# One test for narrow targets per engine, with the network written out in each path

**Profile.** The page is one execution under the profiler, slowest core; times in us unless marked ns, Lnnn a source line. Parts: engine busy times, 40 slices in busy tenths (PEclk is TensorE's granted clock), DMA queues, the critical chain, the costliest instruction groups (busy, mean ns, idle before and its releaser), DMA issues.

```text
span 2992.8 us, 79206 instructions
## 1 busy us (share of the span) xinstructions
PE 2566.3 (86%) x26124; PEld 2178.0 (73%) x26125; DVE 2266.1 (76%) x5453; ACT 1820.1 (61%) x3904; POOL 1545.0 (52%) x1710
## 2 busy tenths in 40 slices
PE   0759999996999999995768889898886699999995
PEld 0649999993788888885338888898885566666662
DVE  8876666664777777773558888888885699999995
ACT  0027777761455555540337777777773699999990
POOL 0017777771667777770026666666661144444440
PEclk9979999997999999997989999999997799999998
DMA  4013211111222211110871111111112122222220
GB/s 161 0 28 82 48 37 37 37 31 45 49 45 47 47 33 33 30 25 10 349 300 37 33 36 33 36 33 36 32 32 74 68 95 92 93 95 91 91 74 4
DMA packets 126910, 191.45 MB, mean 64 GB/s; under 512 B 44660, under 2 KB 103500, under 8 KB 123128
## 3 DMA queue, kind: packets, MB, share of 16 engines
q1 hardware_dynamic: 85176, 176.32, 18.2%
q0 software_dynamic: 41664, 14.30, 4.9%
HBM read 141.04 MB, written 49.47 MB: 64 GB/s over the span
## 4 chain that ended last, share of the span: by engine, by line
DVE 32%; PE 26%; issue 17%; POOL 9%; DMA 8%; ACT 5%; DVEq 3%; ACTq 0%; SPq 0%; POOLq 0%
PE acc L1692 14%; POOL rows L687 9%; DVE edge_keys L1563 7%; PE acc L1672 7%; DMA rows<-x_table,gather_row 4%; DVE big L1584 4%; DVE rows L1125 3%; DMA t_table<-big 3%; DVE big L1602 2%; ACT L784 2%; DVE big L1137 2%; DVE moving L1177 1%; PE acc L1874 1%; PE acc L1850 1%; DVE big L1046 1%
## 5 line engine op out<-in xcount | busy, mean ns | idle before, releaser
L1692 PE MATMUL acc<-big 128*128 128x144 bf16 (+1 forms) x10044 | 908.9, 254 | 133.4 <-DVE big L1050 95.5
L1692 PEld LDWEIGHTS acc<-big 128*128 128x128 bf16 x10044 | 796.1, 103 | 226.2 <-issue 98.9
L749 ACT ACTIVATE node_work<-count,edge_keys 128x128 bf16<-128x128 f32 x2418 | 725.6, 387 | 35.4 <-PE acc L1672 15.6
L687 POOL DMA_INDIRECT rows<-t_table,gather_row x496 | 477.1, 962 | 257.3 <-issue 130.0
L1672 PE MATMUL acc<-select,hot_lane 128*128 128x32 f32 (+2 forms) x4836 | 573.0, 277 | 22.5 <-DVE select L1255 21.9
L1672 PEld LDWEIGHTS acc<-select,hot_lane 128*128 128x128 f32 x4836 | 562.3, 194 | 29.3 <-issue 27.5
L687 POOL DMA_INDIRECT rows<-h_table,src_node x434 | 448.4, 1033 | 214.0 <-issue 120.6
L755 ACT ACTIVATE hot_lane<-node_work 128x1664 f32<-128x1664 bf16 x186 | 296.0, 1591 | 420.7 <-PE acc L1672 418.5
L687 POOL DMA_INDIRECT rows<-x_table,gather_row x372 | 358.4, 964 | 270.8 <-DMA x_table<-xc 157.8
L1672 PE MATMUL acc<-big,edge_keys 128*128 128x400 bf16 x2418 | 430.6, 333 | 21.7 <-DVE edge_keys L1563 21.6
L1090 DVE TENSOR_TENSOR big<-acc,hot_window 128x432 f32<-128x432 f32 (+2 forms) x496 | 295.4, 604 | 186.5 <-PE acc L1692 159.4
(11 more groups left out here) (339 smaller groups left out, 3112.7 us busy)
## 6 DMA issues: line engine op xcount, KB each, us to landing
t_table<-big SPq DMA_DIRECT2D x25, 1840.0 KB, 6.5
hot_lane<-near_rows SPq DMA_DIRECT2D x62, 416.0 KB, 3.5
hot_lane<-window_rows SPq DMA_DIRECT2D x62, 416.0 KB, 3.5
big<-lane_rows SPq DMA_DIRECT2D x62, 224.0 KB
big<-lane_rows SPq DMA_DIRECT2D x62, 192.0 KB, 3.2
big<-lane_rows SPq DMA_DIRECT2D x62, 160.0 KB
big<-rel_rows SPq DMA_DIRECT2D x62, 160.0 KB
rows<-t_table,gather_row POOLq DMA_INDIRECT x496
```

The source lines that it names most:

```text
L687: nc.gpsimd.indirect_dma_start(out=rows[:, s, k, 0:dim], out_offset=None, in_=table, in_offset=bass.IndirectOffsetOnAxis(ap=row[:, t:t + 1 ...
L749: last = nc.scalar.activation(lane_far[:, k * P:(k + 1) * P], count[:, 0:P], ACT.Abs, scale=-1.0, bias=dst_key[:, bass.ds(g * G + k, 1)])
L1692: last = M.matmul(to[:, k - k0, :], hot_T[ph][s][c][:, k * P:(k + 1) * P], x_part[ph][i][:, c * XW[ph]:(c + 1) * XW[ph]], start=(c == 0 an ...
```

**Old kernel.**

| what | before |
|---|---|
| time, median of 3 runs | 2996.43 us |
| time of the profiled execution | 2994.64 us |
| span of the profile | 2992.8 us |
| PE (TensorE) busy | 2566.3 us (86%) |
| DVE (VectorE) busy | 2266.1 us (76%) |
| ACT (ScalarE) busy | 1820.1 us (61%) |
| POOL (GpSimd) busy | 1545.0 us (52%) |
| share of the chain that ended last: DVE, PE, issue | 32%, 26%, 17% |
| instructions | 79206 |

**Computes.**

```python
x = _layernorm(x + L0(x, edge_index, edge_attr_16))          # mean of edge features by target
x = _layernorm(x + L1(x, edge_index, edge_type_8, ...))      # two relational layers: 16 -> 32 -> 16, 8 relations
x = _layernorm(x + L2(x, deg_isqrt, ..., edge_type_230))     # hyperbolic layer, 230 relations
x = _layernorm(x + L3(x, edge_attr_8, ...))                  # tensor product, silu, sum by source
...
def _rgcn_layer(x, src, dst, edge_type, W, root, bias):      # L1, called twice
    out = x @ root + bias
    x_src = x[src]
    for r in range(W.shape[0]):
        mask = (edge_type == r).astype(x.dtype)
        s = jax.ops.segment_sum(x_src * mask[:, None], dst, num_segments=x.shape[0])
        cnt = jax.ops.segment_sum(mask, dst, num_segments=x.shape[0])
        agg = s / jnp.clip(cnt, 1.0)[:, None]
        out = out + agg @ W[r]
    return out
```

**Modification.** The tests at the single sweeps are gone. On each of the two engines one `If`/`Else` stands ahead of the first sweep, and the whole rest of the engine's program is written out twice, once with `near_path` true and once false. What used to stand between the sweeps is indented into the function `network(near_path)` and otherwise unchanged. On TensorE the matmuls that clear the accumulators for "l0" (`clear(BANKS_B0)`) stood ahead of the first test and now stand behind it. Cut to its core, without the lines that are only indented:

```diff
-            def messages(ph):
-                with dve.If(narrow):
-                    messages_of(ph, True) if ph != "l0" else near_first()
-                with dve.Else():
-                    messages_of(ph, False) if ph != "l0" else wide_first()
...
-            dve.wait_ge(s_attr16, 16)
-            dve.wait_ge(s_lstored, 64)
-            messages("l0")
+            def network(near_path):
+                dve.wait_ge(s_attr16, 16)
+                dve.wait_ge(s_lstored, 64)
+                near_first() if near_path else wide_first()
...
-            messages("l1a")
+                messages_of("l1a", near_path)
...
-            messages("l1b")
+                messages_of("l1b", near_path)
...
-            def rest_of_network(near_path):
                 messages_of("l2", near_path)
...
             with dve.If(narrow):
-                rest_of_network(True)
+                network(True)
             steps[0], asked[0], posed[0] = counted
             with dve.Else():
-                rest_of_network(False)
+                network(False)
...
-            def scatter_first():
+            def scatter_first(near_path):
...
                 clear(BANKS_B0)
-                with pe.If(narrow):
+                if near_path:
                     pe.load(first, first_off0[0:1, 0:1, :])
                     pairs(pe, near_group, tail=2)
-                with pe.Else():
+                else:
                     pairs(pe, wide_group)
                 close(s_summed)
 
-            def scatter(ph, near_path=None):
+            def scatter(ph, near_path):
...
-                if near_path is not None:
-                    sweep(near_group if near_path else all_blocks_group)
-                    return
-                with pe.If(narrow):
-                    sweep(near_group)
-                with pe.Else():
-                    sweep(all_blocks_group)
+                sweep(near_group if near_path else all_blocks_group)
...
-            scatter_first()
+            def network(near_path):
+                scatter_first(near_path)
...
-            scatter("l1a")
+                scatter("l1a", near_path)
...
-            scatter("l1b")
+                scatter("l1b", near_path)
...
-            def rest_of_network(near_path):
                 pe.wait_ge(s_xpart, 3)
                 pe.wait_ge(s_wsel, 1)
                 scatter("l2", near_path)
...
             with pe.If(narrow):
-                rest_of_network(True)
+                network(True)
             turn[0] = counted
             with pe.Else():
-                rest_of_network(False)
+                network(False)
```

More of the change, by code:

```diff
@@ L1401, in _ @@
-            V.reciprocal(inv_rel[:, :, :], inv_rel[:, :, :]).then_inc(s_inv, 1)
-            dve.wait_ge(s_inv, 1)
-            V.memset(tick[:, :], 0.0).then_inc(s_sumread, 1)
-            messages("l1a")
[L1407 to L1425, removed]
@@ L1426, in _ @@
-            dve.wait_ge(s_hin, 16)
-            split_features("l1b", h_in)
-            messages("l1b")
[L1429 to L1483, removed]
@@ L1484, in _ @@
-            windows(dve, evacuate)
-            dve.wait_ge(s_ev_v, 4 * NW)
-            link(V.tensor_tensor(na[:, :, :], loopv[:, :, :], loopv[:, :, :], ALU.mult))
-            link(V.reduce_sum(s_["a"][:, :], na[:, :, :], AX_X))
-            to_act(V.tensor_scalar(s_["b"][:, :], s_["a"][:, :], MIN_NORM, None, ALU.max))
-            to_act(V.memset(tick[:, :], 0.0))
-            link(V.reciprocal(s_["c"][:, :], s_["c"][:, :]))
-            link(V.tensor_tensor(s_["c"][:, :], s_["c"][:, :], s_["d"][:, :], ALU.mult))
@@ L1493, in _, with mean_of, evacuate @@
-            link(V.tensor_tensor(loopv[:, :, :], loopv[:, :, :], bc(s_["c"], D), ALU.mult))
-            V.memset(tick[:, :], 0.0).then_inc(s_sumread, 1)
-            def rest_of_network(near_path):
+            def network(near_path):
+                dve.wait_ge(s_attr16, 16)
+                dve.wait_ge(s_lstored, 64)
+                near_first() if near_path else wide_first()
+                dve.wait_ge(s_summed, 1)
+                link(V.tensor_copy(sums_0.rearrange("p (k b) f -> p k (b f)", k=BANKS_B0),
+                                   acc_bank[0:BN0, 0:BANKS_B0, 0:BANK_B0 * F0]))
+                firsts_0 = sums_0.rearrange("p (k b) f -> p k b f", k=BANKS_B0)[:, 1:, 0, :]
+                to_tensor(V.tensor_tensor(firsts_0, firsts_0,
+                                          acc_bank[0:BN0, 0:BANKS_B0 - 1, BANK_B0 * F0:(BANK_B0 + 1) * F0], ALU.add))
+                counts = counts_ps.rearrange("p (w r) -> p w r", r=R1)
+                link(V.reduce_sum(deg[:, :], counts, AX_X))
+                to_act(V.tensor_scalar(s_["f"][:, :], deg[:, :], 1.0, None, ALU.max))
+                link(V.reciprocal(s_["h"][:, :], s_["f"][:, :]))
+                link(V.tensor_tensor(na[:, :, :], misc[:, 0:NW * D].rearrange("p (w d) -> p w d", d=D), bc(s_["h"], D), ALU.mult))
+                link(V.tensor_tensor(nb[:, :, :], na[:, :, :], xin[:, :, :], ALU.add))
+                link(V.reciprocal(s_["g"][:, :], s_["g"][:, :]))
+                link(V.tensor_tensor(s_["f"][:, :], s_["g"][:, :], deg[:, :], ALU.mult))
+                link(V.tensor_scalar(s_["f"][:, :], s_["f"][:, :], EPS, None, ALU.add))
+                link(V.reciprocal(s_["f"][:, :], s_["f"][:, :]))
+                link(V.tensor_tensor(w_node[:, :], s_["g"][:, :], s_["f"][:, :], ALU.mult))
+                layer_norm(nb[:, :, :])
+                V.memset(tick[:, :], 0.0).then_inc(s_table, 1)
+                split_features("l1a", xc)
+                link(V.tensor_scalar(inv_rel[:, :, :], counts, 1.0, None, ALU.max))
+                V.reciprocal(inv_rel[:, :, :], inv_rel[:, :, :]).then_inc(s_inv, 1)
+                dve.wait_ge(s_inv, 1)
+                V.memset(tick[:, :], 0.0).then_inc(s_sumread, 1)
+                messages_of("l1a", near_path)
+                by_half = [slice(j * NB_HALF, (j + 1) * NB_HALF) for j in range(2)]
+                def mean_of(j, d):
+                    to = totals_b[:, by_half[j], 0:d]
+                    give(V.tensor_tensor(to, to, inv_key[:, by_half[j]][:, :, None].to_broadcast([P, NB_HALF, d]), ALU.mult))
+                to_tensor(V.memset(tick[:, :], 0.0))
+                link(V.tensor_copy(inv_key[:, :], misc[:, 0:NB]))
+                mean_of(0, D)
+                give(V.tensor_copy(x_blkT, acc[:, 6 * BANK:6 * BANK + 4 * NB_HALF].rearrange("p (c b) -> p c b", b=NB_HALF)))
+                mean_of(1, D)
+                split_weights()
+                for j in range(2):
+                    taken()
+                    V.tensor_scalar(h_b[:, j, :], acc[0:NB_HALF, j * BANK:(j + 1) * BANK], 0.0, None, ALU.max).then_inc(s_h, 1)
+                for j in range(2):
+                    taken()
+                    give(V.tensor_copy(h_bT[:, 4 * j:4 * j + 4, :],
+                                       acc[:, (2 + j) * BANK:(2 + j) * BANK + 4 * NB_HALF].rearrange("p (c b) -> p c b", b=NB_HALF)))
+                dve.wait_ge(s_hin, 16)
+                split_features("l1b", h_in)
+                messages_of("l1b", near_path)
+                V.scalar_tensor_tensor(gather_row[:, :], src_row[:, :], float(R2), rel230_f[:, :], ALU.mult, ALU.add
+                                       ).then_inc(s_index, 1)
+                mean_of(0, H1)
+                mean_of(1, H1)
+                split_relations()
+                for j in range(2):
+                    taken()
+                    V.tensor_copy(x_blk[:, j, :], acc[0:NB_HALF, j * BANK:j * BANK + BN * D]).then_inc(s_y, 1)
+                dve.wait_ge(s_yin, 16)
+                link(V.tensor_tensor(nb[:, :, :], nb[:, :, :], xc[:, :, :], ALU.add))
+                layer_norm(nb[:, :, :])
+                link(V.tensor_tensor(na[:, :, :], xc[:, :, :], xc[:, :, :], ALU.mult))
+                link(V.reduce_sum(s_["a"][:, :], na[:, :, :], AX_X))
+                to_act(V.tensor_scalar(s_["b"][:, :], s_["a"][:, :], MIN_NORM, None, ALU.max))
+                link(V.tensor_scalar(s_["d"][:, :], s_["c"][:, :], 1.0 - BALL_EPS, -1.0 + BALL_EPS, ALU.min, ALU.max))
+                link(V.tensor_scalar(s_["e"][:, :], s_["d"][:, :], 1.0, None, ALU.add))
+                link(V.tensor_scalar(s_["a"][:, :], s_["d"][:, :], -1.0, 1.0, ALU.mult, ALU.add))
+                link(V.reciprocal(s_["a"][:, :], s_["a"][:, :]))
+                to_act(V.tensor_tensor(s_["f"][:, :], s_["e"][:, :], s_["a"][:, :], ALU.mult))
+                link(V.reciprocal(s_["h"][:, :], s_["c"][:, :]))
+                link(V.scalar_tensor_tensor(s_["e"][:, :], s_["g"][:, :], 0.5, s_["h"][:, :], ALU.mult, ALU.mult))
+                link(V.tensor_tensor(s_["f"][:, :], s_["d"][:, :], s_["d"][:, :], ALU.mult))
+                link(V.tensor_scalar(s_["a"][:, :], s_["f"][:, :], 1.0 / 13, 1.0 / 11, ALU.mult, ALU.add))
+                for k in (9, 7, 5, 3, 1):
```

(192 more changed lines are left out.)

**Forecast.** Single-instruction order at the seams, not any engine's rate, sets the time there. Seams save 11.4 us, tests perhaps tenths more, the start costs 0.5 to 1: about 10.8 us off 2996.43 gives 2985.6 us, range 2981.5 to 2989.5.

**Effect.** The kernel needs nearly the same time, 0.3% less.

The kernel after the change takes 2987.92 us (median of 9 runs, 2985.38 to 2989.6), against 2996.58 us before (9 runs, 2995.28 to 2998.7). The ratio is 0.997 with a 95% interval from 0.996 to 0.998: 8.7 us less. The profiled execution took 2989.52 us, its span is 2987.6 us.

What follows compares the result with a forecast made beforehand.

Steps and rivals of the forecast that it cites:

- The cause it named: Between the first sweeps: unexplained stretches of 2.52, 6.45 and 3.31 us are jumps over the wide-target bodies and will vanish.
- First seam: Behind the first sweep: removing the jump over the wide body takes 2.4 us of the 2.52 us stretch off.
- Second seam: Behind the second sweep: VectorE idles 5.87 us ahead of the tick releasing TensorE; some 5.8 us come off.
- Third seam: Behind the third sweep: 3.2 us come off, with TensorE's own jump hidden under VectorE's next work.
- The start: Before the first sweep: TensorE's test, formerly taken during the clearing matmuls, now precedes them and delays the sweep 0.5 to 1 us.
- The step that failed: In the sweeps, 2,600 us of loops: instructions and waits stay the same, and nothing else should fill the gaps.
- The sum of the prediction: Whole kernel: 11.4 us off at three seams, perhaps tenths more from tests, less the later start; net about 10.8 us.
- The rival of the prediction: Three sweeps, roughly 90 double passes: code placement costs 0.2 us each, 18 us, ending about 3004 us; slower had chance 0.03.

Runs made afterwards that it cites:

- the second traces: Kernel before and kernel after the change, each run once more unchanged for a second trace; 2996.85 us (ratio 0.9998) and 2989.77 us (ratio 0.9975).

**Why the prediction was right, and where it was not.**

The prediction was 2985.6 us (2981.5 to 2989.5), faster; measured were 2987.92 us, 8.7 us less than before. The cause it named is the one the runs show: after the body for narrow targets, each engine jumped over the body for wide targets, and the first instruction behind the jump waited for its code. With those jumps gone, the idle stretches of 2.52, 6.45 and 3.31 us at the three seams between the first four sweeps fell to 0, 1.01 and 0.02 us, and the seams became 12.1 us shorter in all.

- **First seam, between "l0" and "l1a": 2.4 us forecast, 2.9 measured.** It was TensorE's jump: with VectorE's program alone changed, TensorE's idle time there stayed (2.98 us), and with TensorE's alone changed the seam was shorter by 2.5 us. The term was a little small because the closing matmuls ran faster too, 0.43 us in place of 0.81, when they followed at once.
- **Second seam, between "l1a" and "l1b": 5.8 us forecast, 5.9 measured.** This is the largest part of the gain, and it was VectorE's jump: it idled 5.87 us before its tick, the write of one element that releases TensorE; with VectorE's program alone changed all of it went, and with TensorE's alone changed 6.01 us stayed. About half was not the jump's own, which the prediction did not see. With the jumps kept and the 1848 KB of weights sent about 4 us later, the idle time was 2.92 us: the packets with VectorE's next code had stood behind the weights.
- **Third seam, between "l1b" and "l2": 3.2 us forecast, 3.3 measured**, again VectorE's. The 272 KB transfer beside it added at most 0.3 us: with it sent later, VectorE idled 3.12 us in place of 3.40 and 3.29 in two traces before.
- **The start: 0.5 to 1 us later forecast.** The test ahead of the clearing matmuls costs 0.15 us, by the kernel with the clearing put back ahead of it. The sweep started later by more (0.45 and 0.61 us counted from VectorE's tick, in two traces each), since the clearing itself took 7.30 and 7.50 us in place of 6.83 and 7.19. But that time varies from 6.61 to 7.43 us where the clearing comes first, so it is not shown that the change made it longer. That the forecast size came true was luck.
- **The step that failed: "the sweeps themselves keep their instructions and waits", so that nothing is given back.** Seams and test make 12.0 us, and 8.2 to 8.7 arrived. The sum of the prediction, 10.8 us, was nearer only by luck, because it put the seams too low and the test too high. Three stretches are longer in each of the five traces in which one or both programs were changed than in any of the three in which neither was.
  - The sweep "l1a", from its third group on, took 462.6 to 463.7 us and then 464.6 to 468.1. It is paced by GpSimd's 372 gathers, which make up 54% of the chain of waits there. They were busy for 358.5 and 357.3 us before and 358.9 and 360.9 after.
  - The sweep "l2" took 928.3 to 928.5 us and then 929.2 to 930.1.
  - The serial stretch behind "l2", from VectorE's last L1150 to the third L1602 (its next long stage), took 81.1 to 81.3 us and then 83.4 to 83.8. Its matmuls ran more slowly. The 56 of L1915 took 10.7 and 10.8 us before and 12.3 twice after; the mean granted clock in the 26 us around them was 0.63 of 2.4 GHz before and 0.57 after, so more of the stretch fell on the lower level, 1.2 GHz.

The end of the kernel gives about 1 us back in turn. In the traces the losses weigh more than in the medians: the spans of the two pairs of traces differ by 5.2 and 6.4 us only.

What makes these stretches longer is open. It is not chance alone, as the eight traces show, and not the mere shift in time: with the weights sent later the end of "l2" came 3.0 us earlier, and "l2" and the stretch behind it took as long as before; with VectorE's program alone changed it came 2.7 us earlier, and both were longer. Whether it is where the code lies or how the matmuls ahead of the stretch fall was not taken apart, and the longer gathers were not either. The rival of the prediction, 0.2 us more in each double pass of the loops, is not what happened: the last 564 us of the sweep "l1b" are the same within about 0.1 us in all eight traces. Spread over some 30 pairs of groups, the extra time of the kernel after would be 0.03 to 0.13 us a pair in "l1a" and 0.04 to 0.06 in "l2", an estimate from the times above.

The Trainium skill, in "Runtime: NRT & Kernel Launch", section "Instruction fetch mechanics", says that a taken branch whose target isn't in the pages at hand forces a fetch of the target by DMA before execution goes on. The trace agrees: of the instruction packets six went from each of the two queues with the jumps, and VectorE waited 2.92 to 6.01 us for its next instruction behind one. The Trainium skill, in "Advanced Engine Details and Errata", section "Control Flow Timing", puts an unconditional branch at about 51 ns and a compare-and-branch at about 108 ns. For the test that is near the 0.15 us at the start; for a long jump the measurement decides, at some fifty times that figure and more.

**What to carry to other kernels.**

- Where a run-time test chooses between two long bodies, what costs is not the test (0.15 us here) but the jump over the other body at its end: 2.5 to 3.1 us with no large transfer in its way, if nothing queued on the engine covers it. Put such seams where the engine has queued work, or test once and write the paths out.
- Don't start a large transfer in the same moment as a jump; sending 1848 KB of weights about 4 us later halved the wait, from 5.87 to 2.92 us. In the time of the whole that was 2.7 us, not clear of the noise.
- Judge by the seam and the total both. Here 12 us at the seams became 8 to 9 in the total. With VectorE's program alone changed the kernel took 3.1 us less, and with TensorE's alone nothing measurable.

**What the runs showed of the hardware that was not expected.**

TensorE's jump cost nothing at the second seam and 2.5 us at the first. With TensorE's jumps kept and VectorE's gone, TensorE started 0.09 us after the end of VectorE's tick at the second seam: its 26 last matmuls took 5.77 us there and 1.29 us at the first, and the code was fetched while they ran. The granted clock fell differently almost a millisecond after the last of the jumps that were taken away: the same 16 matmuls behind "l2" took 8.13 us at a mean granted clock of 0.74 before and 9.01 us at 0.66 after, and 7.96 and 8.74 us in the second traces. With TensorE's program alone changed they took 7.55 us, less than before, and yet the stretch as a whole was 2.3 to 2.5 us longer.
